# A two-round graph network: degree products in three row groups, gates kept in PSUM, row stores on ScalarE's queue

**Trace summary.** The page is one execution under the profiler, slowest core; times in us unless marked ns, Lnnn a source line. Parts: engine busy times, 40 slices in busy tenths (PEclk is TensorE's granted clock), DMA queues, the critical chain, the costliest instruction groups (busy, mean ns, idle before and its releaser), DMA issues.

```text
span 1109.7 us, 15479 instructions
## 1 busy us (share of the span) xinstructions
PE 1037.3 (93%) x3895; PEld 503.4 (45%) x3895; DVE 866.7 (78%) x2172; ACT 763.0 (69%) x1904; POOL 790.9 (71%) x791
## 2 busy tenths in 40 slices
PE   4899999999999999999959899999999999999990
PEld 2444454445454454544424444444544454454440
DVE  4889988888878888788847887777877877878862
ACT  1396887999988999889957765555556555554331
POOL 6777777777777777775027377777777777777775
PEclk9899999999999999999979999999999999999995
DMA  6799899999999999999867544344334434333310
GB/s 208 240 313 362 286 311 340 314 375 347 318 341 320 362 348 337 323 331 349 294 225 226 168 125 114 115 128 120 116 119 122 116 118 126 117 112 100 104 53 30
DMA packets 125229, 246.04 MB, mean 222 GB/s; under 512 B 25742, under 2 KB 62521, under 8 KB 125140
## 3 DMA queue, kind: packets, MB, share of 16 engines
q1 hardware_dynamic: 96820, 193.47, 50.7%
q0 software_dynamic: 25088, 49.87, 15.3%
q10 hardware_dynamic: 3232, 1.72, 0.6%
HBM read 143.64 MB, written 102.88 MB: 222 GB/s over the span
## 4 chain that ended last, share of the span: by engine, by line
PE 50%; ACT 20%; DVE 18%; issue 7%; DMA 3%; POOL 1%; SPq 1%; ACTq 0%; DVEq 0%; POOLq 0%
ACT lnbuf L771 11%; PE psN L598 5%; DVE st L881 4%; PE psI L599 4%; PE psI L600 4%; PE psR L581 4%; PE psR L583 4%; PE psZ L603 4%; PE psR L585 4%; PE psZ L605 4%; PE psZ L604 4%; PE psV L633 2%; PE psS L558 2%; ACT psV L793 2%; PE psH L619 2%
## 5 line engine op out<-in xcount | busy, mean ns | idle before, releaser
L771 ACT ACTIVATE lnbuf<-lnbuf,small 128x128 f32<-128x128 f32 (+1 forms) x784 | 321.7, 488 | 13.8 <-DVE small L1038 13.7
L445 POOL DMA_INDIRECT srcbuf<-h_rows,pos x196 | 193.1, 985 | 113.2 <-DMA h_rows<-rows 53.7
L477 POOL DMA_INDIRECT out_rows<-h,idx x196 | 201.1, 1026 | 75.6 <-issue 52.5
L445 POOL DMA_INDIRECT dstbuf<-in_x,idx x192 | 194.8, 1015 | 58.5 <-issue 57.0
L445 POOL DMA_INDIRECT srcbuf<-in_x,idx x192 | 192.5, 1003 | 60.0 <-issue 57.0
L757 ACT ACTIVATE rn<-rn,bias 128x512 f32<-128x512 f32 x98 | 70.7, 722 | 127.6 <-DVE rn L1001 127.2
L881 DVE BATCH_NORM_STATS2 st<-lnbuf 128x6 f32<-128x256 f32 x392 | 148.1, 419 | 1.9 <-DMA lnbuf<-in_x 1.8
L745 ACT ACTIVATE rn<-psR,bias 128x512 f32<-128x512 f32 x98 | 66.7, 681 | 93.4 <-PE psR L589 78.1
L977 DVE TENSOR_TENSOR_SCAN aT<-same,aT,psS 128x512 f32<-128x512 bf16 x96 | 122.1, 1272 | 1.8 <-PE psS L558 1.8
L752 ACT ACTIVATE zz<-psZ,bias 128x512 f32<-128x512 f32 x98 | 66.5, 679 | 69.1 <-PE psZ L605 69.1
L1015 DVE TENSOR_TENSOR dd<-zz,dd 128x512 f32<-128x512 f32 x98 | 67.4, 688 | 55.0 <-ACT zz L752 54.9
(11 more groups left out here) (189 smaller groups left out, 1827.2 us busy)
## 6 DMA issues: line engine op xcount, KB each, us to landing
lnbuf<-in_x SPq DMA_DIRECT2D x97, 512.0 KB, 7.4
out_rows<-lnbuf SPq DMA_DIRECT2D x97, 512.0 KB, 6.6
same<-rows_d SPq DMA_DIRECT2D x98, 128.0 KB
deg_rep<-deg_d SPq DMA_DIRECT2D x98, 128.0 KB
h_rows<-srcbuf SPq DMA_DIRECT2D x49, 256.0 KB
xd_spill<-dstbuf SPq DMA_DIRECT2D x49, 256.0 KB, 5.2
h_rows<-rows SPq DMA_DIRECT2D x49, 256.0 KB
dstbuf<-xd_spill SPq DMA_DIRECT2D x49, 256.0 KB, 2.7
```

The lines of the kernel that those rows point to most:

```text
L445: nc.gpsimd.indirect_dma_start(out=buf[:, tcol(t)], out_offset=None, in_=rows_of, in_offset=bass.IndirectOffsetOnAxis(ap=index(t), axis=0) ...
L477: nc.gpsimd.indirect_dma_start(out=out, out_offset=bass.IndirectOffsetOnAxis(ap=idx[:, 2, c:c + 1], axis=0), in_=h1[:, tcol(c)], in_offset ...
L771: last = nc.scalar.activation(lnbuf[s % LN_RING][0:n, r, :], lnbuf[s % LN_RING][0:n, r, :], ACT.Identity, bias=small[v][0:n, 4, c:c + 1], ...
```

**Timings so far.**

| what | value |
|---|---|
| time, median of 3 runs | 1113.23 us (1111.6 to 1116.47) |
| time of the profiled execution | 1111.45 us |
| its span | 1109.7 us |
| busy over the span: PE, DVE, ACT, POOL | 93%, 78%, 69%, 71% |
| busy in 300 to 400 us: PE, DVE, ACT, POOL | 98.23, 83.47, 89.78, 77.13 us |
| DMA share in 300 to 400 us | 0.96 |
| busy in 800 to 900 us: PE, DVE, ACT, POOL | 100.00, 77.00, 57.13, 76.52 us |
| DMA share in 800 to 900 us | 0.42 |
| one gather of round two, one scatter (mean) | 985 ns, 1026 ns |

**Task.**

```python
for t in range(2):
    m = concat([h[src], h[dst]]) @ W_msg[t].T + b_msg[t]
    agg = segment_sum(m, dst)                  # so the bias of m counts deg times
    gi = agg @ W_ih[t].T + b_ih[t]
    gh = h @ W_hh[t].T + b_hh[t]
    r = sigmoid(ir + hr); z = sigmoid(iz + hz)
    n = tanh(inn + r * hn)
    h = where(deg > 0, (1 - z) * n + z * h, h)
out = layernorm(x + h)
```

**Modification.** The six rows of `degl` and `WB` are laid out three times, at partitions 0, 32 and 64, so each of the three degree products has its own group of rows; they now stand next to each other, behind the product into psN. The tanh writes n into psI and the sigmoid writes z into psZ; VectorE reads both from there, so the next step's first products into psI and psZ wait for the state's update. VectorE also reads psD in place of its copy. The stores of the row stream leave SyncE's program for ScalarE's: the first piece of a step behind its tanh, the others in the next step.

```diff
 def degl_load(g):
-    for r in (1, 2):
-        sp.dma_start(degl[d][3 * (r - 1):3 * r, :],
-                     rows_d[r:r + 1, cols(b)].broadcast_to([3, SLOTS])).then_inc(degl_in[d], 16)
+    for i in range(GROUPS):
+        sp.dma_start(degl[d][32 * i:32 * i + 6, :],
+                     bass.AP(rows_d.tensor, EP + b * SLOTS, [[EP, 2], [0, 3], [1, SLOTS]]))\
+          .then_inc(degl_in[d], 16)
...
 def stream(g):
-    loads = [s for s in range(SUBS) if STAT_STEP[s] == g + 1]
-    stores = [s for s in range(SUBS) if APPLY_STEP[s] == g]
-    for n in range(max(len(loads), len(stores))):
-        for s in loads[n:n + 1]:
+    for s in range(SUBS):
+        if STAT_STEP[s] == g + 1:
             ln_load(s)
-        for s in stores[n:n + 1]:
-            ln_store(s)
...
 def turn_dst(b):
         pe.wait_ge(hT_ready, b)
+        pe.wait_ge(scanned, b)
...
 def gates(g):
     nc.tensor.matmul(psR[:, :], WD[t][:, r_], dhT[v][:, :], start=False, stop=False)
-    pe.wait_ge(degl_in[d], (g // 3 + 1) * 32)
-    nc.tensor.matmul(psR[:, :], WB[t][:, r_], degl[d][:, :], start=False, stop=True).then_inc(r_done, 1)
-    pe.wait_ge(npre_done, g)
-    nc.tensor.matmul(psI[:, :], WB[t][:, n_], degl[d][:, :], start=True, stop=False)
-    pe.wait_ge(z_ready, g)
-    nc.tensor.matmul(psZ[:, :], WB[t][:, z_], degl[d][:, :], start=True, stop=False)
     pe.wait_ge(rh_done, g)
     nc.tensor.matmul(psN[:, :], WH[t][:, 2 * P:3 * P], h, start=True, stop=True).then_inc(n_done, 1)
+    pe.wait_ge(degl_in[d], (g // 3 + 1) * 16 * GROUPS)
+    nc.tensor.matmul(psR[:, :], WB[t][group(0), r_], degl[d][group(0), :], start=False, stop=True).then_inc(r_done, 1)
+    pe.wait_ge(updated, g)
+    nc.tensor.matmul(psI[:, :], WB[t][group(1), n_], degl[d][group(1), :], start=True, stop=False)
+    pe.wait_ge(zd_done, g)
+    nc.tensor.matmul(psZ[:, :], WB[t][group(2), z_], degl[d][group(2), :], start=True, stop=False)
...
 def sigmoid_r(g):
-        act.wait_ge(updated, g)
+        act.wait_ge(tanh_done, g)
 def sigmoid_z(g):
-        act.wait_ge(zd_done, g)
-    nc.scalar.activation(zz[:, :], psZ[:, :], ACT.Sigmoid, ...)
+    nc.scalar.activation(psZ[:, :], psZ[:, :], ACT.Sigmoid, ...)
 def tanh(g):
-    nc.scalar.activation(rn[:, :], rn[:, :], ACT.Tanh, ...)
+    nc.scalar.activation(psI[:, :], rn[:, :], ACT.Tanh, ...)
...
+def ln_store(g, first):                                   # on ScalarE
+    pieces = [s for s in range(SUBS) if APPLY_STEP[s] == g]
+    for s in pieces[0:1] if first else pieces[1:]:
+        k = s % LN_RING
+        act.wait_ge(ln_done, s + 1)
+        nc.scalar.dma_start(sub_rows(out, s), lnbuf[k][0:sub_p(s)]).then_inc(ln_out[k], 16)
...
 for b in range(NB):                                       # ScalarE, first round
         evac_h(b + 1)
+    ln_store(b - 1, False)
     ...
     tanh(b)
+    ln_store(b, True)
...
 def times_deg(g):
-    dhT = deg_rep * (hT if t == 0 else h1)
+    dve.wait_ge(z_done, g - 1)
+    dhT = deg_rep * (psD if t == 0 else h1)
 def h_minus_n(g):                                         # VectorE
-    dd = h - rn
+    dd = h - psI
 def update(g):
-    dd = zz * dd;  h' = rn + dd
+    dd = psZ * dd;  h' = psI + dd
```

More of the change, by code:

```diff
@@ L19 @@
 FIRST = 1
+GROUPS = 3
+BR = (GROUPS - 1) * 32 + 6
 SKIP = float(1 << 20)
@@ L95, in build @@
         rn = sb("rn", [P, SLOTS])
-        zz = sb("zz", [P, SLOTS])
         dd = sb("dd", [P, SLOTS])
         same = [sb(f"same{k}", [P, SLOTS], BF16) for k in range(2)]
-        degl = [sb(f"degl{k}", [6, SLOTS], BF16) for k in range(3)]
+        degl = [sb(f"degl{k}", [GROUPS * 32, SLOTS], BF16) for k in range(3)]
         deg_rep = [sb(f"deg_rep{k}", [P, SLOTS], U16) for k in range(2)]
@@ L105, in build @@
         WH = [sb(f"WH{t}", [P, 3 * P]) for t in range(2)]
-        WB = [sb(f"WB{t}", [6, 3 * P], BF16) for t in range(2)]
+        WB = [sb(f"WB{t}", [BR, 3 * P], BF16) for t in range(2)]
         bias = [sb(f"bias{t}", [P, 4]) for t in range(2)]
@@ L156, in build @@
         wihT = [over_h1(2 * 3 * P).rearrange("p (c g) -> p c g", c=2) for _ in range(2)]
-        bm_rep = [over_h1(2 * 6).rearrange("p (c r) -> p c r", c=2) for _ in range(2)]
+        bm_rep = [over_h1(2 * BR).rearrange("p (c r) -> p c r", c=2) for _ in range(2)]
         bias_f = over_h1(3 * P)
@@ L260, in tcol, with group @@
             return slice(t * P, (t + 1) * P)
+        def group(i):
+            return slice(32 * i, 32 * i + 6)
         def sub_rows(ap, s):
@@ L347, in ln_load @@
                 sp.dma_start(lnbuf[k][0:sub_p(s)], sub_rows(x, s)).then_inc(ln_in[k], 16)
[L349 to L352, removed]
             def spill(b):
@@ L519, in mult_bias @@
                 for c in range(2):
-                    last = nc.tensor.matmul(to[0:6, 0:3 * P], bm_rep[t][:, c, :], wihT[t][:, c, :],
+                    last = nc.tensor.matmul(to[0:BR, 0:3 * P], bm_rep[t][:, c, :], wihT[t][:, c, :],
                                             start=(c == 0), stop=(c == 1))
@@ L585, in gates @@
                 nc.tensor.matmul(psR[:, :], WD[t][:, r_], dhT[v][:, :], start=False, stop=False)
-                pe.wait_ge(degl_in[d], (g // 3 + 1) * 32)
-                if b == 0:
-                    pe.wait_ge(w_ready, t + 1)
-                nc.tensor.matmul(psR[:, :], WB[t][:, r_], degl[d][:, :], start=False, stop=True).then_inc(r_done, 1)
-                if g >= 1:
-                    pe.wait_ge(npre_done, g)
-                nc.tensor.matmul(psI[:, :], WB[t][:, n_], degl[d][:, :], start=True, stop=False)
-                if g >= 1:
-                    pe.wait_ge(z_ready, g)
-                nc.tensor.matmul(psZ[:, :], WB[t][:, z_], degl[d][:, :], start=True, stop=False)
                 if g >= 1:
@@ L598, in gates @@
                 nc.tensor.matmul(psN[:, :], WH[t][:, 2 * P:3 * P], h, start=True, stop=True).then_inc(n_done, 1)
+                pe.wait_ge(degl_in[d], (g // 3 + 1) * 16 * GROUPS)
+                if b == 0:
+                    pe.wait_ge(w_ready, t + 1)
+                nc.tensor.matmul(psR[:, :], WB[t][group(0), r_], degl[d][group(0), :], start=False, stop=True).then_inc(r_done, 1)
+                if g >= 1:
+                    pe.wait_ge(updated, g)
+                nc.tensor.matmul(psI[:, :], WB[t][group(1), n_], degl[d][group(1), :], start=True, stop=False)
+                if g >= 1:
+                    pe.wait_ge(zd_done, g)
+                nc.tensor.matmul(psZ[:, :], WB[t][group(2), z_], degl[d][group(2), :], start=True, stop=False)
                 nc.tensor.matmul(psI[:, :], WA[t][:, n_], aT[v][:, :], start=False, stop=False)
@@ L749, in sigmoid_z @@
                 act.wait_ge(z_done, g + 1)
-                if g >= 1:
-                    act.wait_ge(zd_done, g)
-                nc.scalar.activation(zz[:, :], psZ[:, :], ACT.Sigmoid, bias=bias[g // NB][:, 1:2])\
+                nc.scalar.activation(psZ[:, :], psZ[:, :], ACT.Sigmoid, bias=bias[g // NB][:, 1:2])\
                   .then_inc(z_ready, 1)
@@ L756, in tanh @@
                 act.wait_ge(npre_done, g + 1)
-                nc.scalar.activation(rn[:, :], rn[:, :], ACT.Tanh, bias=bias[g // NB][:, 2:3]).then_inc(tanh_done, 1)
+                nc.scalar.activation(psI[:, :], rn[:, :], ACT.Tanh, bias=bias[g // NB][:, 2:3]).then_inc(tanh_done, 1)
             def evac_rows(b):
@@ L839, in _ @@
                 search(g)
+                ln_store(g - 1, False)
                 ln_apply(g, 0, 4)
@@ L845, in _ @@
                 tanh(g)
+                ln_store(g, True)
                 ln_apply(g, 10, None)
@@ L864, in _ @@
             nc.vector.memset(carry[0:1, 0:1], 0.0)
+            nc.vector.memset(sel[0:BR, :], 0.0)
             for a in (f_src, f_dst, near[:, 1, :]):
@@ L904, in _ @@
                     last = nc.vector.tensor_copy(bm_rep[t][:, c, :],
-                                                 bcol[:, 2 * t + c:2 * t + c + 1].broadcast_to([P, 6]))
+                                                 bcol[:, 2 * t + c:2 * t + c + 1].broadcast_to([P, BR]))
             last.then_inc(bm_ready, 1)
@@ L940, in _ @@
             dve.wait_ge(consts, 2)
-            link(nc.vector.tensor_tensor(sel[0:6, 0:3], ident[0:6, 0:3], ident[0:6, 3:6], ALU.add))
+            for i in range(GROUPS):
+                one = ident[group(i), 32 * i:32 * i + 6]
+                last = nc.vector.tensor_tensor(sel[group(i), 0:3], one[:, 0:3], one[:, 3:6], ALU.add)
+            link(last)
             def gate_bias(t):
@@ L950, in bias_rows @@
                 if t == 1:
-                    take(bias_f[0:6, :], psV[0:6, 0:3 * P], n)
+                    take(bias_f[0:BR, :], psV[0:BR, 0:3 * P], n)
                 dve.wait_ge(w_taken, n)
@@ L954, in bias_rows @@
                 for k in range(3):
-                    link(nc.vector.tensor_copy(part[k][0:6, :], rem[0:6, :]))
+                    link(nc.vector.tensor_copy(part[k][0:BR, :], rem[0:BR, :]))
                     if k < 2:
```

(18 more changed lines are left out.)

**Outcome.** Run time stayed within half a per cent, up by 0.31%.

The changed kernel takes 1117.65 us (median of 20 runs, 1113.77 to 1120.3) against 1113.37 us of the kernel before (20 runs): ratio 1.0031, 95% interval 1.002 to 1.0042. It is slower by 0.3%. The profiled execution has a span of 1115.9 us, 6.2 us more than before.

The account below looks back on a forecast made before the run. Round one was taken as bound closely by TensorE, ScalarE and the DMA rings, round two by GpSimd; 12 us gained in round one less 4 us for the last store gave about 8 us: 1105 us, range 1087 to 1122 us.

Parts of the forecast that it names:

- TensorE's shorter degree products: Round one, 49 blocks: each block falls by 0.2 to 0.3 us rather than 0.45, counted as 49 x 0.25 = 12 us.
- The size of the saving, 0.45 us a block: TensorE's three degree products: 0.75 us to the product behind them becomes about 0.3 us when groups run side by side.
- The step that GpSimd decides round two: Round two: GpSimd issues gathers and scatters back to back to the end, so TensorE's saving there counts for nothing.
- The 458 us foreseen for these operations: Round two: GpSimd's 160 gathers and 196 scatters after its wait for the last store, 356 x 1.29 us.
- An issue on ScalarE at 0.4 us, 0.8 us a block: Round one: nearly two stores a block move to ScalarE, busy 9.4 of 10.5 us, making about 10.2 us.
- the strongest way to the other side, 1150 us: Round one: full rings make each issue hold ScalarE about 1 us; 11.3 us a block, 40 us more; no own chance.
- The last store "some 4 us later": End of the row stream: its last store is issued behind ScalarE's search work, costing 4 us of the 12 us gain.

**Why the prediction was wrong.**

The forecast was 1105 us, faster by 8 us; the kernel became slower by 4.3 us. The measured time lay inside the stated range, on the other side of the time before.

**The main cause was not in the forecast: the hold of n and z in PSUM through round one.** Keeping n in psI and z in psZ makes TensorE's next degree products wait for the state's update instead of for z. The forecast put this at nothing, without a reason. VectorE makes that update behind the row stream's chain of roots. In one block TensorE waited 3.41 us, and its next two products ran at half clock, 2.08 us instead of 1.12 us. From 100 to 550 us these waits came to 24.8 us (before, 10.1 us for z), and the time at 1.2 GHz went from 6 to 31 us. In the chain of waits that leads to the end TensorE has 0.2% of these 450 us before and 19% in the changed kernel. GpSimd's first scatter came 10.75 us later than before, at 645.32 us. With the hold taken out of round one alone it came at 637.25 us, TensorE was out of that chain again, and the kernel took 1109.81 us, ratio 0.9965 (0.9954 to 0.9977) to the kernel before: the loss is gone with this one edit. How the 8 us divide between the wait and the clock was not measured by itself.

**The step that failed beside it: TensorE's shorter degree products were to shorten round one by 0.25 us a block, 12 us in all. Nothing came.** With the hold taken out of round one TensorE's busy time from 100 to 550 us was 427.7 us instead of 438.5 us, and yet the scan of the round's last block started at 550.9 us, before at 550.3 us. With n and z in SBUF and the stores on SyncE, so that the row groups were nearly all that was left of the change, it started 1.81 us later than before. A TensorE that is busy for 98 of 100 us need not be what the round waits for. The chain of waits of the kernel before, from 100 to 550 us, goes by

```profile
by line: ACT lnbuf L771 24.8%; issue 13.4%; DVE st L881 9.7%; ACT psV L793 5.1%; DMA lnbuf<-in_x 4.0%; ACT rn L745 3.7%; ACT rn L757 3.5%; DVE rn L1001 3.4%; DVE rn L995 3.3%; ACT above L785 3.1%; DVE small L1032 2.8%; DVE small L1030 2.6%;
```

The row stream's scaling on ScalarE and its statistics on VectorE lead; summed over all lines ScalarE has 45.2%, VectorE 35.5% and TensorE 0.2%. Which of these lines would have to become shorter for round one was not tried.

**The size of the saving, 0.45 us a block, was right.** The three degree products start together, and 0.75 us became 0.32 us; in round two a block fell from 10.25 to 9.82 us.

**The step that GpSimd decides round two, so that TensorE's gain counts for nothing there, was wrong.** From 650 to 1050 us the chain of the kernel before is TensorE alone; in the changed kernel it is GpSimd and the time between its operations, without TensorE. So here the shorter block did pay: GpSimd's 356 operations from the first scatter to the last take 463.05 us instead of 467.6 us, and with the three products put back into one group of rows they took 470 us, 13.7 us of it waiting for rows that TensorE finished late, and the kernel 6.6 us more (1124.28 us). The 458 us foreseen for these operations is about what they take with hardly a long one (1.1 us or more): 470 us less those 13.7 us.

The shorter block also has a price. With n and z in SBUF and the block at 9.82 us, the 356 operations took 478 us, for 57 of them were long instead of 19: nearly all of these started just after a VectorE pass with two operands in SBUF had begun. 39 of the 57 fell before 830 us; from then on TensorE itself had to wait for gathers. With n and z in PSUM they took 463 us. So the same hold that cost about 8 us in round one gave back 15 us in round two, against the same kernel with n and z in SBUF in both rounds (1125.2 us).

**An issue on ScalarE at 0.4 us, 0.8 us a block, was nearly right, and the strongest way to the other side, 1150 us, did not happen.** An issue took 0.34 to 0.38 us beside a running activation. With the stores back on SyncE the kernel took 1121.13 us, 3.5 us more: this part of the change is a gain. The last store "some 4 us later", for the move to ScalarE, did not come: with n and z in SBUF it was issued at 633.40 us on ScalarE and at 633.46 us on SyncE. In the changed kernel it was issued 10.5 us later than before, and with the stores back on SyncE 14 us later. All but 2.6 us of that delay goes with the hold, not with the move.

What stays open: without any hold in round one the first scatter is still 2.6 to 3 us later than before. The three degree loads, the later product into psR and the reading of psD are all left in those kernels, and they were not taken apart. The loads are a rival that remains: their issues take SyncE's queue three times 0.59 us a step where two took 0.27 us each before.

**What to carry to other kernels.**

Before a result is left in its PSUM bank to save a buffer, ask who frees the bank now: here it was an engine with a long chain of small operations ahead of the freeing pass, and six of the 17 waits that came of it, 1.8 to 3.8 us long, were followed by products at half clock. Before a saving on a busy engine is counted, read whether the chain of waits runs through that engine at that stage: here a busy share of 98% stood beside 0.2% of the chain. When an engine is freed, look at the one that then sets the pace and at what it meets: a schedule in which two engines run at the same period may avoid a collision that a faster one runs into. Eight of GpSimd's operations, about 10.26 us, matched the block of 10.25 us; with the hold in both rounds, two operations were long at that block time and 19 at 9.82 us. An edit that costs in one stage and pays in another is best tried in each stage by itself.

**What the runs showed of the hardware that was not expected.**

GpSimd's indirect transfers of 128 rows take 0.94 to 1.02 us, and 1.3 to 1.4 us on the mean of the long ones when VectorE runs a two-operand pass with both operands in SBUF beside them; with n and z in PSUM none of the 18 to 21 long ones that were left between 640 and 1050 us lay beside the passes that read them, but all beside the product of degree and h, which still reads SBUF twice. The order of starts matters: over all seven kernels, 176 of the 179 operations that started 0.05 to 0.45 us after such a pass had begun were long, 5 of the 528 others beside one, and none of those beside no such pass. VectorE's pass itself kept its 0.66 to 0.70 us on the mean, also where it began inside a running operation of GpSimd. The Trainium skill, "SBUF — State Buffer", "SBUF: two separate sides", tells of a port pair that VectorE and GpSimd share and that an operation of VectorE with two SBUF inputs takes against a GpSimd operation that reads SBUF; the traces agree on which passes collide. By the page the one that comes second is fully blocked; the traces show this for GpSimd alone, which became longer by some 0.3 to 0.45 us when it came second, and not for VectorE.
